# Graph layer and eight-expert FFN on one core: 32 unused bytes in SBUF ahead of the constants and ahead of one x2 buffer

**Trace summary.** The page is one execution under the profiler, slowest core; times in us unless marked ns, Lnnn a source line. Parts: engine busy times, 40 slices in busy tenths (PEclk is TensorE's granted clock), DMA queues, the critical chain, the costliest instruction groups (busy, mean ns, idle before and its releaser), DMA issues.

```text
span 2309.5 us, 33135 instructions
## 1 busy us (share of the span) xinstructions
PE 2269.9 (98%) x10204; PEld 1853.4 (80%) x10204; DVE 1695.7 (73%) x2890; ACT 1356.5 (59%) x1982; POOL 221.5 (10%) x300
## 2 busy tenths in 40 slices
PE   5999999999999999999999999999999999999998
PEld 4888888888888888888888888877877787887877
DVE  7766666666666666666666666549999999999997
ACT  4777667666677666766767667653433434343433
POOL 2100000000000000000000000001011111011111
PEclk7999999999999999999999999999999999999999
DMA  3323223322223222222323222346766676676765
GB/s 115 128 110 118 106 103 118 115 112 102 116 109 118 109 109 116 112 109 109 118 107 115 105 118 110 119 147 222 228 222 227 220 228 224 227 227 222 232 211 181
DMA packets 125344, 343.08 MB, mean 149 GB/s; under 512 B 11482, under 2 KB 51586, under 8 KB 125314
## 3 DMA queue, kind: packets, MB, share of 16 engines
q1 hardware_dynamic: 124018, 342.04, 41.8%
q10 hardware_dynamic: 1296, 0.66, 0.1%
HBM read 174.88 MB, written 167.77 MB: 148 GB/s over the span
## 4 chain that ended last, share of the span: by engine, by line
PE 88%; DVE 5%; issue 2%; ACT 1%; DMA 1%; DVEq 0%; ACTq 0%; SPq 0%
PE bank L950 29%; PE bank L943 27%; PE bank L945 27%; DVE h2l L863 4%; PE bank L935 2%; PE bank L917 1%; ACT h2h L639 1%; DMA z2d<-z_scratch 1%; DVE z2d L855 1%; PE bank L927 1%; DVE x_in L871 0%; DMA z_scratch<-z 0%; DVE h1l L773 0%; ACT z L500 0%; ACT x_buf L544 0%
## 5 line engine op out<-in xcount | busy, mean ns | idle before, releaser
L500 ACT ACTIVATE z<-bank,bn_shift,bn_scale 128x512 f32<-128x512 f32 x1024 | 785.7, 776 | 472.0 <-PE bank L950 467.7
L771 DVE CAST h1h<-z 128x1024 fp32r<-128x1024 f32 x256 | 177.5, 693 | 523.9 <-PE bank L950 522.2
L639 ACT ACTIVATE h2h<-z2d 128x1024 fp32r<-128x1024 f32 x256 | 271.1, 1060 | 392.7 <-PE bank L950 381.5
L943 PE MATMUL bank<-h1h,w_hi 128*128 128x512 f32 x1024 | 411.0, 401 | 0.0
L943 PE MATMUL bank<-h2h,w_hi 128*128 128x512 f32 x1024 | 402.0, 393 | 2.6 <-ACT h2h L639 2.6
L943 PE MATMUL bank<-xh,w_hi 128*128 128x512 f32 x1024 | 402.7, 393 | 0.7 <-ACT xh L524 0.7
L945 PE MATMUL bank<-xh,w_lo 128*128 128x512 f32 x1024 | 402.7, 393 | 0.0
L945 PE MATMUL bank<-h1h,w_lo 128*128 128x512 f32 x1024 | 400.4, 391 | 0.0
L945 PE MATMUL bank<-h2h,w_lo 128*128 128x512 f32 x1024 | 399.5, 390 | 0.0
L863 DVE TENSOR_TENSOR h2l<-z2d,h2h 128x1024 fp32r<-128x1024 f32 x256 | 350.4, 1369 | 53.0 <-ACT h2h L639 53.0
L855 DVE TENSOR_TENSOR z2d<-z2d,w_bcast 128x1024 f32<-128x1024 f32 x256 | 340.3, 1330 | 1.9 <-DMA z2d<-z_scratch 1.8
(11 more groups left out here) (92 smaller groups left out, 1870.2 us busy)
## 6 DMA issues: line engine op xcount, KB each, us to landing
z_scratch<-z SPq DMA_DIRECT2D x256, 512.0 KB, 2.6
z2d<-z_scratch SPq DMA_DIRECT2D x256, 512.0 KB, 4.0
x_ring<-in_x_dram SPq DMA_DIRECT2D x32, 512.0 KB, 4.2
x_scratch<-x_ring SPq DMA_DIRECT2D x32, 512.0 KB, 3.4
x_in<-x_scratch SPq DMA_DIRECT2D x32, 512.0 KB, 5.2
out_dram<-x_in SPq DMA_DIRECT2D x32, 512.0 KB, 4.8
w_raw<-in_L_ffn_W_dram SPq DMA_DIRECT2D x16, 256.0 KB, 2.9
w_raw<-in_L_ffn_Wo_dram SPq DMA_DIRECT2D x8, 256.0 KB, 3.3
```

The costliest lines, as they stand in the source:

```text
L500: return nc.scalar.activation(z, bank[:, b, :], ACT.Relu, bias=bn_shift[:, layer, i:i + 1], scale=bn_scale[:, layer, i:i + 1])
L639: nc.scalar.activation(h2h[:, e % 2, :], z2d[:, e % ZRING, :], ACT.Copy).then_inc(s_h2h, 1)
L771: nc.vector.tensor_copy(h1h[:, par], z1[:, par]).then_inc(s_h1h, 1)
L943: nc.tensor.matmul(dst, w_at(w_hi, n, e, c, h), hi[:, rows], start=(first and c == 0), stop=False)
```

**Starting point.**

| | before |
|---|---|
| time, median of 3 runs | 2314.77 us (2311.73 to 2315.11) |
| the profiled execution: time, span | 2311.3 us, 2309.5 us |
| granted TensorE clock, mean | 0.993 |
| PE busy (matmuls) | 2269.9 us (98%), 10204 matmuls |
| DVE busy | 1695.7 us (73%) |
| ACT busy | 1356.5 us (59%) |
| chain that ended last | PE 88%, DVE 5%, issue 2%, ACT 1%, DMA 1% |

**Task.**

```python
# x (128, 128, 256): batch, nodes, features; adj (128, 128); all float32
x = x + gnn(layernorm(x), adj)        # gated messages over adj, relu
x2 = layernorm(x)
w = softmax(mean(x2, axis=0) @ Wr + br)            # (nodes, 8 experts)
h = relu(bn1(einsum('bfd,edh->bfeh', x2, W1) + b1))
h = relu(bn2(einsum('bfeh,ehk->bfek', h, W2) + b2))
y = einsum('bfeh,ehd->bfed', h, Wo) + bo
out = x + einsum('bfed,fe->bfd', y, w)
```

**Modification.** Two tensors of 32 bytes per partition are allocated and never used. The first stands ahead of all others and moves everything behind it by 32 bytes. The second stands ahead of `xh0` and `xl0`, which thus move by 64 bytes in all. `w_bcast`, `w_diag`, `z2d`, `h2h`, `h2l`, `x1_in` and `yT` are allocated where the inner group (`side_a`) began, so the second pad doesn't move them. Afterwards the weights (`w_hi`, `w_lo`), x2, h1 and h2, high and low parts, begin at multiples of 64 bytes. No instruction is added or removed.

```diff
+        line_pad = sb("line_pad", [P, 8])
         ident = sb("ident", [P, P])
         ones = sb("ones", [P, P])
         neg_half = sb("neg_half", [P, 2 * EC])
...
             shift2 = sba("shift2", [P, 2, Q])
+            line_pad_x = sba("line_pad_x", [P, 8])
             xh = [sba("xh0", [P, HW], F32R), xh1]
             xl = [sba("xl0", [P, HW], F32R), xl1]
```

**Estimate beforehand.** TensorE was taken to bound both stages, so only matmul pace could matter much. 2314.8 - 10.2 (odd x2 buffer) - 3.8 (h1) = 2300.8 us; predicted 2302 us, range 2274 to 2314.

**After the run.** Faster: a run takes 0.55% less time than it did.

After the change the kernel takes 2300.61 us (2299.74 to 2302.64, 6 runs) against 2313.99 us for the kernel before, timed beside it: a ratio of 0.9945, 95% interval 0.9932 to 0.9958. The change saves 13 us, within the range that was forecast.

What follows compares the result with a forecast made beforehand.

Steps and rivals of the forecast that it cites:

- TensorE's pace is the only thing that can move the end: Both stages: TensorE busy 600.00 us from 800 to 1400 us, 597.10 of 600.00 last; only matmul pace matters much.
- 1.36 us for a half of layer 1 in one slot and 1.40 in the next: Near 951 and 1004 us: six matmuls at 227 ns each, then at 233; start address the likely reason.
- The slow slots read the odd buffer, which lies 32 bytes past a multiple of 64: Layer 1: 1.40 us slots read odd x2, 32 bytes off; 1.36 us slots read even x2, on a multiple.
- the rule: Layer 1: x2's start modulo 64 sets the matmul pace; on a multiple, six take 1.36 us instead of 1.40.
- The size, 1,536 x 6.7 ns = 10.2 us: Layer 1: the odd x2 buffer feeds 16 x 8 x 12 = 1,536 matmuls, giving back 6.7 ns each, 10.2 us.
- 3.8 us from the matmuls of layer 2, which read h1, in the same slots: First six h1 matmuls of a unit take 1.39 us, next six 1.36; 16 x 8 x 0.03 = 3.8 us more.
- h1 lies 32 bytes off as well, yet runs fast: Layer 2: h1 is 32 bytes off, yet its second half runs at 227 ns; argued against a larger gain.
- Aligned weights may quicken every matmul: All 9,216 matmuls: one nanosecond each would be 9 us; no row prices it.
- Little is won in the last stage: Last stage: VectorE busy 557.91 of 600.00 us, with single 3.37 us subtractions on the chain, so little gain.
- the rival: Last stage: moved buffers meet VectorE or GpSimd differently; 3,072 x 6.7 ns = 21 us lost, 2325 us; chance of slower 0.06.

**Why the prediction was right, and where its reasons were wrong.**

The time was forecast well, 2302 us against 2300.61, but the cause that was given for it was wrong, and in part the number was luck. The pad that was to put everything on multiples of 64 also happened to put the one slow buffer at the weights' own offset, and both x2 buffers feed equally many matmuls, so the price of the wrong buffer was that of the right one.

**Main cause.** The kernel gains because the buffer for the x2 of even groups (`xh0`/`xl0`, the even buffer) now starts at the same offset modulo 128 bytes as the weights that it is multiplied with (the same modulo 256 as well: which of the two is the period was not told apart). Before, weights stood at 32 and that buffer at 0. The six matmuls for one half of the output features on that buffer went from 1.401 to 1.361 us; such a group of six is called a half below. With nothing but the 32 bytes ahead of this buffer added, which puts it *off* the multiples of 64 like the other operands of the FFN, the kernel takes 2299.51 us, the whole gain. With only the weights moved by 64 bytes from the kernel after, so that all operands stay on multiples of 64, it takes 2312.94 us and the gain is gone; with only the weights moved by 32 it takes 2341.54 us. What counts is the distance between weights and data: a half takes 1.36 us at 0, 1.37 at 64 and 1.40 at 32 or 96. The first pad, ahead of all constants, is not needed for the gain.

**TensorE's pace is the only thing that can move the end.** Right. PE is busy for 600.00 of 600 us of the graph stage before and after; no other engine's busy time changed by more than 0.6 us, and the granted clock is 1.00 in the stretches compared.

**1.36 us for a half of layer 1 in one slot and 1.40 in the next (a slot is the work on one group) show an effect of the start address.** Right; after the change all slots have 1.36. But it is the address against that of the weights, not the address by itself.

**The slow slots read the odd buffer, which lies 32 bytes past a multiple of 64.** Wrong, and this is the step that failed. The slots were labelled one off; counted from the first layer-1 matmul, the slots with 1.40 us halves read the even buffer, the only one that was already on a multiple of 64. From there the wrong rule followed. With the odd buffer put onto a multiple of 64, in the kernel before, the kernel took 2323.7 us and not the 2299 to 2303 that the rule gives.

**The size, 1,536 x 6.7 ns = 10.2 us.** Right, since both buffers feed equally many matmuls: 256 halves went from 1.401 to 1.361 us, 10.2 us.

**3.8 us from the matmuls of layer 2, which read h1, in the same slots.** Right in kind, too large: the first h1 halves in those slots went from 1.428 to 1.411 us in the mean, 128 x 0.017 = 2.2 us, and the second ones took 0.3 us more in all. With the 10.2 us this makes the 12.1 us by which the stage with layers 1 and 2 became shorter. The prediction took the difference between first and second halves, part of which is there in every slot (in the kernel after, the first halves still average 1.411 us and the second ones 1.363).

**h1 lies 32 bytes off as well, yet runs fast.** This row spoke against the rule and was taken only as a cap on the gain. It was the clue: h1 was at the weights' own offset. With h1 moved by 32 bytes from the kernel after (what lies behind it moved by 64) its second halves rise to 1.40 us and the kernel takes 2325.92 us.

**Aligned weights may quicken every matmul.** No. With weights and data all at 32, or all at 64, a half on x2 takes the same 1.361 us.

**Little is won in the last stage.** Right: layer 3 went from 747.9 to 748.9 us. Its data and weights had the same offset before and after, and it hardly answers to the pace anyway: with the weights moved by 32, its halves of under 1.43 us rose from 1.3656 to 1.4000 us in the mean, 17.6 us over 512, but the stage grew by 3.5 us, for VectorE is busy for 93% of the time from 1600 to 2200 us and TensorE's slack took the rest. So the rival, 21 us lost there, could not have come out in full even if the pads had changed that distance.

**By the Trainium skill.** The page "SBUF — State Buffer", section "Specifications (TRN2)", gives SBUF lines of 16 bytes. All starts here are multiples of 32, so by that figure alone no 32-byte move would change an access; the runs differ, by 29 us between the kernel with the weights moved by 32 (2341.54) and with them moved by 64 (2312.94), and the measurement decides: the line size does not give the time of such a pair. The same page, "Operand start alignment", says of its rule that it is about legality and that nothing was timed.

**What stays open.** Why the distance matters was not tried. An overlap of the weight load for one matmul with the data of another would fit, as the load runs beside the matmul in these traces, but no run isolates it. Nor was it tried whether the high or the low weights are the partner, or distances other than 0, 32, 64 and 96 modulo 128; nor do the runs tell whether the period is 128 or 256 bytes. The starts themselves are counted from the order of the allocations and were not read from a trace.

**What to carry to other kernels.**

Where TensorE is busy throughout with `fp32r` matmuls like these, look at the starts of weights and moving data together, modulo 128 bytes (better 256, as all fast pairs here were equal by that too): equal offsets gave 226.8 ns for a 128x512 matmul, unequal ones up to 233.5, 3% more. "Everything on a multiple of 64" is not that condition. A small tensor that is added or removed shifts this silently, so two kernels that differ in allocations alone can differ by 1.8% (2299.51 us with all operands at one offset, 2341.54 with the weights 32 bytes away). Other data types and shapes were not tried. And a natural experiment in a trace is worth only as much as the label on its two sides: count the slots from the first instruction before saying which buffer is read.

**What the runs showed of the hardware that was not expected.**

- Start to start, a 128x512 `fp32r` matmul took 1.361 / 6 = 226.8 ns at distance 0, 1.374 / 6 = 229 ns at 64, and 1.400 / 6 = 233.3 ns at 32 or 96, at a granted clock of 1.00.
- The slow pace outlasts its cause a little: in slots with slow x2 the first h1 half, itself at distance 0, took 1.428 us in the mean against 1.411 in the others. Its six matmuls followed one another, in the median, after 230, 236, 228, 232, 231 and 227 ns, so the pace was back only at the sixth. With h1 slow, the halves on `xh1` behind it, also at distance 0, take 1.389 us in the mean. Why is open.
- At distance 0 the steps from start to start are 226 or 227 ns in the median. At distance 64 they come in threes, 226, 229 and 232 ns (the kernel with the weights moved by 64).
- At distance 0 it makes no difference where weights and data start: all at 32 modulo 128, 2299.51 us; all at 64, 2300.61 us.
